# The last chunk's output transposed by TensorE and normalised by ScalarE, in the tail of a two-layer kernel

## What was changed

Only chunk 3's output is treated differently. Behind the last unit TensorE multiplies slices of 128 features x 128 tokens of `X` (as the weights) with an identity, four to a PSUM bank, so that tokens stand on partitions, in 32 groups over six banks. Its statistics are eight one-column matmuls with `S1` or `S2` as the weights, so that mean and variance also stand one token to a partition, and VectorE and ScalarE compute on 128x4. ScalarE then evicts each bank with one activation (scale `rt`, bias `nmt`) into an f32 buffer that lies over chunk 3's part of `X`, and issues the store itself, in rows of 512 features of one token, to an output `outt` of tokens by features. VectorE's finals of chunk 2 go into 16 buffers over chunk 2's part of `X` in place of four. The moments of chunk 3 come after the ninth final of chunk 2.

```diff
--- before.py
+++ after.py
@@ -82,8 +82,9 @@
     bf_ = dram_in("bf", [128, KT])
     wr = dram_in("wr", [128, KT * E])
     am = dram_in("am", [128, KT * ER])
-    out = nc.dram_tensor("out", [NTC, KT, 128, TW], F32,
+    out = nc.dram_tensor("out", [NTC - 1, KT, 128, TW], F32,
                          kind="ExternalOutput").ap()
+    outt = nc.dram_tensor("outt", [4, 128, D], F32, kind="ExternalOutput").ap()
     rdr = nc.dram_tensor("rdr", [NTC, KT, 128, TW], BF16, kind="Internal").ap()
     udr = nc.dram_tensor("udr", [2, KT, 128, TW], BF16, kind="Internal").ap()
 
@@ -141,6 +142,10 @@
         smr = sbuf("smr", [128, 4], F32)
         rsr = sbuf("rsr", [128, 4], F32)
         wn = sbuf("wn", [128, 4 * E], BF16)
+        mt = sbuf("mt", [128, 4], F32)
+        vt = sbuf("vt", [128, 4], F32)
+        rt = sbuf("rt", [128, 4], F32)
+        nmt = sbuf("nmt", [128, 4], F32)
 
         pm = [psum(f"pm{i}") for i in range(NB)]
         ph_ = psum("ph")
@@ -151,6 +156,11 @@
         def xt(tc, kt):
             o = (tc * KT + kt) * TW
             return X[:, o:o + TW]
+
+        def fstage(tc, k):
+
+            o = (tc * KT + 2 * k) * TW
+            return X[:, o:o + 2 * TW].bitcast(F32)
 
         def xpiece(tc, p):
             o = (tc * KT + 4 * p) * TW
@@ -192,9 +202,18 @@
         s_wx = sem("s_wx")
         s_g = sem("s_g")
         s_fin = sem("s_fin")
+        s_tr = sem("s_tr")
+        s_fint = sem("s_fint")
+        s_nmt = sem("s_nmt")
+        s_o2 = [sem(f"s_o2_{i}") for i in range(16)]
+        s_o3 = [sem(f"s_o3_{i}") for i in range(16)]
         s_v = sem("s_v")
 
         block = st.enter_context(nc.Block())
+
+
+
+        tbank = [ph_, plog] + pm
 
 
 
@@ -282,7 +301,7 @@
                         reload(c)
             reload(3)
 
-            for k in range(64 + 64):
+            for k in range(64 + NST):
                 if k < 64:
                     i = NO_OF[(1, k % KT, k // KT)] - 1
                     sy.wait_ge(s_spill[i % NST], 16 * (i // NST + 1))
@@ -299,12 +318,14 @@
                     sy.wait_ge(s_fin, j + 1)
                     sy.dma_start(out[j // KT, j % KT, :, :], ostg[j % NO]
                                  ).then_inc(s_out[j % NO], 16)
-            for j in range(124, 128):
-                sy.wait_ge(s_fin, j + 1)
-                sy.dma_start(out[j // KT, j % KT, :, :], ostg[j % NO]
-                             ).then_inc(s_out[j % NO], 16)
+            for n in range(KT):
+                sy.wait_ge(s_fin, 64 + n + 1)
+                sy.dma_start(out[2, n, :, :], fstage(2, n % 16)
+                             ).then_inc(s_o2[n % 16], 16)
             for s in s_out:
-                sy.wait_ge(s, 16 * 128 // NO)
+                sy.wait_ge(s, 16 * 64 // NO)
+            for s in s_o2:
+                sy.wait_ge(s, 32)
 
         @block.tensor
         def _(t):
@@ -415,7 +436,35 @@
                     stats(5, 1)
                 if no == 253:
                     stats(6, 2)
-            stats(7, 3)
+            def by_feature_to_token(g):
+                b, q = g // 8, g % 8
+                bank = tbank[g % 6]
+                if g >= 6:
+                    t.wait_ge(s_fint, g - 5)
+                elif g >= 2:
+                    t.wait_ge(s_evict, NUNITS - 5 + g)
+                if q == 7:
+                    t.wait_ge(s_evict, NUNITS)
+                for j in range(4):
+                    mm = t.matmul(bank[:, j * 128:(j + 1) * 128],
+                                  xt(1, 4 * q + j)[:, b * 128:(b + 1) * 128],
+                                  ident[:, :], start=True, stop=True)
+                mm.then_inc(s_tr, 1)
+
+            for g in range(6):
+                by_feature_to_token(g)
+            t.wait_ge(s_s1, NUNITS)
+            t.wait_ge(s_s2, NUNITS)
+            t.wait_ge(s_var, 7)
+            for b in range(4):
+                o = 3 * TW + b * 128
+                t.matmul(pstA[:, b:b + 1], S1[:, o:o + 128], onesf[:, 0:1],
+                         start=True, stop=True)
+                mm = t.matmul(pstA[:, 4 + b:5 + b], S2[:, o:o + 128],
+                              onesf[:, 0:1], start=True, stop=True)
+            mm.then_inc(s_st, 1)
+            for g in range(6, 32):
+                by_feature_to_token(g)
 
         @block.vector
         def _(v):
@@ -573,15 +622,34 @@
                 if tc < 2:
                     v.wait_ge(s_urel[j % NST], 16 * (j // NST + 1))
                     src = stg[j % NST][:, :]
+                    dst = ostg[j % NO]
+                    if j == 0:
+                        v.wait_ge(s_h, 4)
+                    if j >= NO:
+                        v.wait_ge(s_out[j % NO], 16 * (j // NO))
                 else:
                     src = xt(tc - 2, n)
-                if j == 0:
-                    v.wait_ge(s_h, 4)
-                if j >= NO:
-                    v.wait_ge(s_out[j % NO], 16 * (j // NO))
-                step(v.tensor_tensor(ostg[j % NO], src, rstd[:, :], ALU.mult))
-                v.tensor_tensor(ostg[j % NO], ostg[j % NO], nmr[:, :],
+                    dst = fstage(2, n % 16)
+                    if n >= 16:
+                        v.wait_ge(s_o2[n % 16], 16)
+                step(v.tensor_tensor(dst, src, rstd[:, :], ALU.mult))
+                v.tensor_tensor(dst, dst, nmr[:, :],
                                 ALU.subtract).then_inc(s_fin, 1)
+
+            def moments_by_token():
+
+                v.wait_ge(s_st, 8)
+                step(v.tensor_scalar(mt[:, :], pstA[:, 0:4], 1.0 / D, None,
+                                     ALU.mult))
+                step(v.tensor_tensor(nmt[:, :], mt[:, :], mt[:, :], ALU.mult))
+                step(v.scalar_tensor_tensor(vt[:, :], pstA[:, 4:8], 1.0 / D,
+                                            nmt[:, :], ALU.mult,
+                                            ALU.subtract))
+                v.tensor_scalar(vt[:, :], vt[:, :], 0.0, EPS,
+                                ALU.max, ALU.add).then_inc(s_var, 1)
+                v.wait_ge(s_rstd, 8)
+                v.scalar_tensor_tensor(nmt[:, :], mt[:, :], -1.0, rt[:, :],
+                                       ALU.mult, ALU.mult).then_inc(s_nmt, 1)
 
             v.memset(wrt[:, KT * E:KT * E + 24], 0.0).then_inc(s_zero, 1)
             v.wait_ge(s_const[0], 16)
@@ -641,11 +709,10 @@
                     for _ in range(4):
                         final(fin)
                         fin += 1
+            final(fin)
+            fin += 1
+            moments_by_token()
             while fin < 96:
-                final(fin)
-                fin += 1
-            moments(7)
-            while fin < 128:
                 final(fin)
                 fin += 1
 
@@ -693,7 +760,25 @@
                                  ).then_inc(s_spill[i % NST], 16)
                 if no in (117, 123, 135, 144, 195, 212, 253):
                     deviation((117, 123, 135, 144, 195, 212, 253).index(no))
-            deviation(7)
+            sc.wait_ge(s_var, 8)
+            sc.activation(rt[:, :], vt[:, :], AF.Ln).then_inc(s_ln, 1)
+            sc.wait_ge(s_ln, 8)
+            sc.activation(rt[:, :], rt[:, :], AF.Exp, scale=-0.5
+                          ).then_inc(s_rstd, 1)
+            sc.wait_ge(s_nmt, 1)
+            for g in range(32):
+                b, q = g // 8, g % 8
+                sc.wait_ge(s_tr, g + 1)
+                if g >= 16:
+                    sc.wait_ge(s_o3[g % 16], 16)
+                sc.activation(fstage(3, g % 16), tbank[g % 6][:, :],
+                              AF.Identity, scale=rt[:, b:b + 1],
+                              bias=nmt[:, b:b + 1]).then_inc(s_fint, 1)
+                sc.wait_ge(s_fint, g + 1)
+                sc.dma_start(outt[b, :, q * TW:(q + 1) * TW],
+                             fstage(3, g % 16)).then_inc(s_o3[g % 16], 16)
+            for s in s_o3:
+                sc.wait_ge(s, 32)
 
     return nc
 
@@ -732,7 +817,8 @@
         in_maps.append(m)
     nc = build_program()
     res = run_bass_kernel_spmd(nc, in_maps, core_ids=list(range(NCORES)))
-    shards = [np.asarray(r["out"]).transpose(0, 3, 1, 2).reshape(T, D)
-              for r in res.results]
+    shards = [np.concatenate(
+        [np.asarray(r["out"]).transpose(0, 3, 1, 2).reshape(T - TW, D),
+         np.asarray(r["outt"]).reshape(TW, D)], axis=0) for r in res.results]
     full = np.concatenate(shards, axis=0)
     return full.reshape(L0_attn_data.shape[0], L0_attn_data.shape[1], D)
```

## What the kernel has to compute

```python
# x: (4, 4096, 4096) f32, 16384 tokens of 4096 features
x = layernorm(x + (x @ (W * block_mask).T + bias))        # masked 32x32 blocks
# layer 2: base product, bias, and a routed low-rank part (8 experts, rank 16, top 2)
w = top2_renormalised(softmax(x @ Wr.T))
lora = einsum('ter,te,eor->to', x @ A, w, Bm) * 2.0
x = layernorm(x + (x @ Wb.T + bias_f + lora))             # eps 1e-5, no scale or shift
```

## The kernel as it stood

| | before |
|---|---|
| time, median of 3 runs (lowest to highest) | 2101.98 us (2100.1 to 2127.93) |
| time of the profiled execution | 2101.44 us |
| its span, slowest of 8 cores (all: 2095.2 to 2099.9) | 2099.9 us |
| PE, weight loads, DVE, ACT, POOL busy | 1871.5, 842.8, 1102.8, 176.0, 107.5 us |
| granted clock of the cores, mean over the span | 0.958 to 0.959 |
| data stored to `out`, 128 transfers of 256 KB | 33.6 MB |

### One profiled run, no edit

One profiled execution on the slowest core, in us unless ns is written; L12 is line 12 of the kernel. 1 busy time (PEld: TensorE's weight loads), 2 busy tenths in 40 slices (PEclk: granted clock), 3 DMA queues, 4 the chain that ended last, 5 costly groups with the idle time before them and its releaser, 6 DMA issues.

```text
span 2099.9 us, 24481 instructions; the slowest of 8 cores (2095.2 to 2099.9 us)
## 1 busy us (share of the span) xinstructions
PE 1871.5 (89%) x8656; PEld 842.8 (40%) x8656; DVE 1102.8 (53%) x1469; ACT 176.0 (8%) x281; POOL 107.5 (5%) x198
## 2 busy tenths in 40 slices
PE   2379999999999999989299999999999999999930
PEld 0134444444444444434144444444444444444410
DVE  1333555555555555658836883223236666432398
ACT  0000000000000000000000101000001010000100
POOL 1200000000000000100000000000000000000000
PEclk9889999999999999999699999999999999999965
DMA  9997666666666666966706444544527878644144
GB/s 163 175 185 142 133 132 141 134 140 140 126 127 132 131 133 132 186 174 159 212 11 123 99 93 90 103 93 89 102 55 163 193 159 189 140 83 77 27 155 165
DMA packets 119401, 273.39 MB, mean 130 GB/s; under 512 B 12400, under 2 KB 61808, under 8 KB 106864
## 3 DMA queue, kind: packets, MB, share of 16 engines
q0 software_dynamic: 27936, 154.22, 43.7%
q1 hardware_dynamic: 63696, 92.43, 14.0%
q10 hardware_dynamic: 27648, 25.18, 3.5%
HBM read 367.27 MB, written 58.72 MB: 203 GB/s over the span
## 4 chain that ended last, share of the span: by engine, by line
PE 82%; DVE 7%; DMA 7%; issue 3%; POOL 0%; ACT 0%; DVEq 0%; ACTq 0%; POOLq 0%
PE pm L389 79%; DMA wt<-w 3%; DVE ovA L582 2%; DMA X<-xk 2%; DMA ovA<-mask 2%; PE pm L399 1%; DVE X L520 1%; DVE tmp L516 1%; PE ph L337 1%; DVE bs L434 1%; DVE S L480 0%; DVE stg L467 0%; PE pstB L323 0%; PE pstA L321 0%; PE plog L343 0%
## 5 line engine op out<-in xcount | busy, mean ns | idle before, releaser
L389 PE MATMUL pm<-X,wt 128*128 128x512 bf16 x8192 | 1810.0, 381 | 97.0 <-DVE wt L445 58.4
L389 PEld LDWEIGHTS pm<-X,wt 128*128 128x128 bf16 x8192 | 803.4, 98 | 1081.1 <-issue 130.7
L467 DVE SCALAR_TENSOR_TENSOR stg<-pm,bat,ovB 128x512 bf16<-128x512 f32 x128 | 96.1, 751 | 385.7 <-PE pm L389 379.8
L686 ACT ACTIVATE sq<-stg 128x512 f32<-128x512 bf16 x192 | 121.0, 630 | 1342.9 <-DVE stg L467 941.7
L488 DVE TENSOR_TENSOR S<-S,sq 128x512 f32<-128x512 f32 x248 | 171.8, 693 | 24.5 <-issue 3.1
L471 DVE SCALAR_TENSOR_TENSOR stg<-pm,bft,X 128x512 bf16<-128x512 f32 x64 | 48.1, 751 | 206.7 <-PE pm L399 200.2
L434 DVE TENSOR_REDUCE bs<-ovA 128x2 f32<-128x2048 bf16 x64 | 143.4, 2278 | 18.4 <-DMA ovA<-mask 18.4
L480 DVE TENSOR_TENSOR S<-S,stg 128x512 f32<-128x512 f32 x186 | 128.8, 693 | 33.2 <-DVE stg L467 21.4
L471 DVE SCALAR_TENSOR_TENSOR X<-pm,bft,X 128x512 bf16<-128x512 f32 x64 | 48.1, 751 | 184.0 <-PE pm L399 184.0
L583 DVE TENSOR_TENSOR ovA<-ovA,nmr 128x512 f32<-128x512 f32 x128 | 88.7, 693 | 14.8 <-DVE ovA L582 1.8
L220 POOL DMA_DIRECT2D wt<-wb x64 | 33.8, 528 | 1018.5 <-PE pm L399 887.6
(11 more groups left out here) (47 smaller groups left out, 174.4 us busy)
## 6 DMA issues: line engine op xcount, KB each, us to landing
wt<-wb POOLq DMA_DIRECT2D x64, 1056.0 KB, 9.1
ovA<-mask POOLq DMA_DIRECT2D x64, 512.0 KB, 8.7
wt<-w POOLq DMA_DIRECT2D x32, 1024.0 KB, 15.2
ovB<-xr SPq DMA_DIRECT2D x128, 256.0 KB, 8.8
out<-ovA SPq DMA_DIRECT2D x128, 256.0 KB, 2.9
X<-xk POOLq DMA_DIRECT2D x32, 512.0 KB, 42.3
rdr<-stg ACTq DMA_DIRECT2D x128, 128.0 KB, 8.9
X<-rdr SPq DMA_DIRECT2D x32, 512.0 KB, 10.2
```

The costliest lines, as they stand in the source:

```text
L389: mm = t.matmul(bank[:, :], w[:, kt * 128:(kt + 1) * 128], xt(tc, kt), start=(kt == 0), stop=(ph == 0 and kt == KT - 1))
L467: v.scalar_tensor_tensor(dst, bank[:, :], bat[:, n:n + 1], xres[i % NXR], ALU.add, ALU.add).then_inc(s_evict, 1)
L686: sc.activation(sq[i % NSQ][:, :], src, AF.Square).then_inc(s_sq, 1)
```

## Measured

New time over old: 0.9845, so faster.

| | before | after |
|---|---|---|
| time, median of 4 runs (lowest to highest) | 2101.93 us (2100.1 to 2127.93) | 2069.25 us (2068.2 to 2069.79) |
| time of the profiled execution | 2101.44 us | 2068.2 us |
| its span, slowest core (all cores) | 2099.9 us (2095.2 to 2099.9) | 2066.6 us (2061.0 to 2066.6) |
| granted clock, mean over the span | 0.958 to 0.959 | 0.963 to 0.968 |

The ratio of after to before is 0.9845, with a 95% interval of 0.9832 to 0.9858: 1.55% faster, 33 us, and so within 2%.

The account below looks back on a forecast made before the run. VectorE and ScalarE strands would end the span near 2054; shared store DMA, 2053 plus landing at best and about 3 us for eight cores, made it 2057. Adding 2 us gave 2059 us, range 2053 to 2074.

Parts of the forecast that it names:

- VectorE's own strand: Behind the last matmul unit: about 3 us of narrow moments and 24 finals of 1.40 us, so VectorE ends near 2050.
- ScalarE's group: Chunk 3's tail: eviction 0.60 us, store issue 0.33, wait about 0.1, a guess of 1.05 us a group, 34 us for 32.
- the case of a group of 1.4 us: Milder outcome in ScalarE's tail: its groups take 1.4 us, end at 2062 and give a time of 2066, under 2% gain.
- ScalarE's start and its supply: ScalarE starts near 2017; four transposing matmuls of 0.22 us, even doubled at low clock, stay near its pace behind six banks.
- DMA, the strand that set the end: Two store streams in the tail: 14.7 MB take 39 us from 2014, so 2053 plus landing; eight cores add about 3 us.
- a ceiling of 375 GB/s: DMA rate for the tail's two store streams, scaled from 184 GB/s at a share of 0.49.
- Two strands that end almost together: VectorE ends near 2050, ScalarE near 2051; with 2.4 us for the last store both end the span near 2054.
- The bound: The 2% limit on the whole time, at 2060 us; chances 0.53 faster by over 2%, 0.45 within, 0.02 slower.

## Review

### Why the prediction was right in its mechanism and 10 us short

The main cause of the outcome is the one forecast: the last chunk's 32 finals (normalising a tile, 1.40 us each), run by VectorE alone before, left VectorE's tail for TensorE and ScalarE, which work beside it. On the slowest core of each kernel VectorE's last instruction moved from 2097.5 to 2050.2 us, 47.3 us earlier. Of that, 14.0 us were given back: before, 2.4 us passed between VectorE's end and the end of the span, and now it is 16.4 us, 10.65 until ScalarE has issued its last store and 5.75 until the stores have landed. 47.3 - 14.0 = 33.3 us is the whole change of the span, 2099.9 to 2066.6. The kernel before with only 16 store buffers in place of four took 2101.12 us against 2101.33, so the gain does not come from them.

- **VectorE's own strand.** Forecast were 3 us of narrow moments and 24 finals of 1.40 us, an end near 2050. It was 2050.2. Right.
- **ScalarE's group, a step that failed.** The forecast was 1.05 us, summed as 0.60 for the eviction, 0.33 for the issue of the store and a guess of 0.1 for the wait on its own end. It was 1.34 us, which over 31 intervals is 9 us. Two terms were short. The activation took 0.777 us, not 0.60, as this one applies a scale and a bias per partition. With a plain copy in its place, and 16 of chunk 2's stores left out so that DMA was relieved, it took 0.597 us, and the time was 5.7 us less than with the fewer stores alone. Whether the operands alone or also the function are the price was not separated; in the kernel before, the logarithm, the exponential and the square of 128x512 all took 0.630 us, so the function made no difference among those. The other term is the gap between two activations: 0.52 to 0.57 us, not 0.43, since 0.16 us pass between the issue and the next activation late in the tail. The prediction did give the case of a group of 1.4 us, with a time of 2066.
- **What a page says of that term.** The Trainium skill, page "ScalarE: Activation LUTs", section "What ACT_TABLE_LOAD costs", states that each pointer operand of one value per partition adds about 93 ns to an activation. The traces here fit that: 777 - 597 = 180 ns for two of them and the change of function together.
- **ScalarE's start and its supply.** Forecast near 2017, it was 2018.2. TensorE worked at 1.2 GHz, half of its clock, where a transposing matmul took 311 ns against 219, not double. It waited 21.9 us for ScalarE, and ScalarE only 0.9 us for it, so the transposes cost nothing. Right, to 1.2 us.
- **DMA, the strand that set the end, and the other step that failed.** The forecast took a ceiling of 375 GB/s from a half-busy stretch (184 GB/s at a share of 0.49), 39 us for 14.7 MB from 2014 on, 3 us for eight cores writing at once, and an end of the span at 2057. It was 2066.6. Most of the error is the start. The sum counts both streams from 2014, but ScalarE could issue no store before 2019, and VectorE's finals stood still from 2014.4 for the statistics and moments. From 2014 to 2018 the slowest core's engines moved 66 GB/s, and they were full only from 2020. From there to 2060 they moved 330 GB/s, so the 14.4 MB left needed about 44 us where 42 were given. The last stores landed 3 us later still, where 1 was given. As an estimate from these figures, about 6 us of the miss are the start, 2 the rate and 2 the landing. Over the eight cores the rate was 325 GB/s from 2022 to 2052, at a share of 1.06. Part of its loss is the layout of the new output: with ScalarE's stores in contiguous blocks it was 350 GB/s, and the time 2064.45 to 2066.27 us against 2068.2 to 2069.79.
- **What a page says of the ceiling.** The Trainium skill, page "HBM Reference", section "Specifications (TRN2)", gives about 358 GB/s to each core when both cores of a pair stream. The contiguous stores came near it with 350 GB/s. The rows of the new layout did not, with 325.
- **Two strands that end almost together.** The prediction took the later of the strands, which is right, but it gave both too early an end. Shortening one strand moves little: with the store issued one group late ScalarE began its last activation 7 us earlier, and the time was 2068.16 us against 2069.25, within the spread. So the DMA engines set the end. With 16 stores (4.2 MB) left out ScalarE's last store still had to be issued at 2060.15, and the time was 2064.57 us: that is what ScalarE's chain alone would give. With both edits the time was 2056.56 us, 12.7 us less, where the sum of the two would be 5.8.

Predicted were 2059 us and a range of 2053 to 2074. Measured were 2069.25 us, inside the range. The higher chance, 0.53, stood on faster by over 2%, and the gain was 1.55%. The bound lay near 2060, and no edit to a single strand reached it (2068.16 us with the store issued late, 2065.79 with the contiguous blocks, 2064.57 with the fewer stores); it took edits to both, so both steps decided on which side the time fell.

### What to carry to other kernels

When the last engine's work is split over two strands, work out each strand's end from its whole period (activation with the operands it really has, semaphore, issue of the store, restart), since a guess of 0.3 us a group becomes 9 us over 32 groups. Then put the sum of all bytes stored against a DMA rate that was measured with the engines full on all cores; a rate scaled up from a half-busy stretch was 15% too high here. Count those bytes from when both streams really run, which was 6 us later here than the forecast had it. Where two strands end within a few us of each other, an edit to one of them alone shows little, so test them together.

### What the runs showed of the hardware that was not expected

- The issue of a store from ScalarE's queue took 0.34 us while ScalarE waited for its own activation before each store. When it issued one group late, without that wait, it took a median of 0.91 us and up to 1.6, and the next activation waited behind it. Full DMA engines alone are not the reason: with the wait it took 0.34 us at a DMA share of 1.07, and without it it went back to 0.34 us, at the same share, a few us after SyncE's last store had been issued (with 16 of SyncE's stores left out). That two queues feed the engines at once, with many stores waiting, is what the slow stretch had besides; this was not tried by itself.
- Stores of 128 rows of 2 KB ran at 325 GB/s a core (mean of eight, both streams together) with one of the two streams in rows 16 KB apart in memory, and at 350 GB/s with both streams contiguous, at the same DMA share of 1.05 to 1.07.
- Eviction from PSUM by ScalarE, 128x512 f32, takes 597 ns as a copy, with f32 output to SBUF as with bf16 output, and 777 ns with scale and bias per partition (f32 output).
